# Head outputs computed with tokens on partitions, scaled by per-token deviations and added before one turn back

### What is the reference?

```python
a = tanh(einsum('ble,hde->blhd', emb, Wa_w) + Wa_b)          # B=4, L=512, E=D=128, H=8
bg = einsum('ble,hde->blhd', emb, Wb_w) + Wb_b
hs = scan over l of: h = a[l] * h + bg[l]
Dx = emb @ D_w.T + D_b
out = (einsum('blhd,hkd->blhk', hs, C_w) + C_b) * Dx[:, :, None, :]
out = (out - mean(out)) * rsqrt(var(out) + eps) * hn_g + hn_b      # over the 128 features of each head and token
sum_heads = (Dx + einsum('h,blhd->bld', head_w, out)) / 8
z = sum_heads @ Wout_w.T + Wout_b
u = z + layernorm(z) * norm_g + norm_b
h_out = u + gelu(u @ ffn1_w.T + ffn1_b) @ ffn2_w.T + ffn2_b
attn = h_out @ proj_w.T + proj_b
x = x + layernorm(attn)
x = x + layernorm(shared_expert(xn) + top-2-of-8 experts(xn))      # xn = layernorm(x)
```

### Which lines change?

The head product takes the states as the stationary tiles and C as the moving matrix, so its result has the tokens on partitions. Its bias comes from a small product with a pair of bias rows, and Dx is transposed once for each block. VectorE multiplies by Dx and takes the statistics from SBUF; GpSimd multiplies by gain and head weight, which are now a row along the free axis. The reciprocal deviation is a number per partition: for five of the eight heads VectorE multiplies by it and adds to the sum in one operation for each 128-token tile, for heads 1, 4 and 7 ScalarE multiplies and VectorE adds. The sum is turned back once by TensorE, in the same PSUM group as the part that holds the means. The deviations come in four parts of heads instead of two. The states, head results and scaled heads have rings of 4, 4 and 6 buffers in place of two sets of 8. In the last stage three of the four blocks are normalised by ScalarE, and one final addition goes to GpSimd. The list of steps is another one throughout, which is left out here.

```diff
-PARTS = [(0, 6), (6, H)]
-HH = len(PARTS)
+
+PARTS = [(0, 3), (3, 6), (6, 7), (7, H)]
+PACKS = [(0, 6), (6, H)]
+HH, HP = len(PARTS), len(PACKS)
+
+
+BY_ACT = [1, 4, 7]
...
+HS, HO, HG = 4, 4, 6
...
+        states, outs, gains = o_t[:, 0, 0:HS, :], o_t[:, 0, HS:HS + HO, :], o_t[:, 1, 0:HG, :]
+        dxd, sT = o_t[:, 1, HG, :], o_t[:, 1, HG + 1, :]
...
-        OWN = [(2, 5, 7)] * (B - 1) + [(1, 3, 5, 7)]
-
-        def adds(c, h=H):
-
-            return sum(k not in OWN[n] for n in range(c + 1) for k in range(H if n < c else h))
+        def o_bank_of(i):
+            return (pc, pt)[i % 2]
+
+        def part_of(h):
+            return next(k for k, (h0, h1) in enumerate(PARTS) if h0 <= h < h1)
...
-                for h in range(H):
-                    nc.gpsimd.tensor_scalar(out=hsel[:, h, :], in0=hstack, scalar1=con[:, C_HM + h:C_HM + h + 1],
-                                            scalar2=None, op0=ALU.mult)
-                nc.gpsimd.tensor_scalar(out=hsel[:, H, :], in0=hstack, scalar1=con[:, C_Q:C_Q + 1],
+                nc.gpsimd.tensor_scalar(out=hsel[:, :], in0=hstack, scalar1=con[:, C_Q:C_Q + 1],
                                         scalar2=None, op0=ALU.mult).then_inc(s_setup, 1)
 
             def x_stats(c):
                 wait(pool, xh, c)
                 rstd(rs_i[:, :], mv_i[:, :, :], nm_i[:, :] if c > 0 else None, var_i, c + 1, rstd_i)
 
+            def turn(c, h):
+                i = c * H + h
+                if i == 0:
+                    pool.wait_ge(s_grow, 17)
+                pool.wait_ge(o_sb, i + 1)
+                wait(pool, accd, i - HG + 1)
+                nc.gpsimd.tensor_tensor(out=tokens(gains[:, i % HG, :]), in0=tokens(outs[:, i % HO, :]),
+                                        in1=grow[:, h:h + 1, :].to_broadcast([P, T, P]), op=ALU.mult).then_inc(gained, 1)
+
             def h_var(c, k):
-                half = slice(PARTS[k][0] * T, PARTS[k][1] * T)
-                pool.wait_ge(o_bn, c * H + PARTS[k][1])
-                link(nc.gpsimd.tensor_scalar(out=ve_h[:, half], in0=st_h[:, half, 2], scalar1=1.0 / P, scalar2=EPS,
-                                             op0=ALU.mult, op1=ALU.add))
-                nc.gpsimd.tensor_tensor(out=rs_h[:, half], in0=ve_h[:, half], in1=mhalf[:, half],
+                h0, h1 = PARTS[k]
+                pool.wait_ge(o_bn, c * H + h1)
+                wait(pool, accd, (c - 1) * H + h1)
+                wait(pool, rq_sb, c * HP)
+                link(nc.gpsimd.tensor_scalar(out=ve_h[:, :, h0:h1], in0=st_h[:, :, h0:h1, 2], scalar1=1.0 / P,
+                                             scalar2=EPS, op0=ALU.mult, op1=ALU.add))
+                nc.gpsimd.tensor_tensor(out=rs_h[:, :, h0:h1], in0=ve_h[:, :, h0:h1],
+                                        in1=mhalf[:, 0:T * (h1 - h0)].rearrange("p (t h) -> p t h", t=T),
                                         op=ALU.pow).then_inc(rstd_h, 1)
-
-            def scale(c, h):
-                if h not in OWN[c]:
-                    pool.wait_ge(scaled, c * H + h + 1)
-                    if h == 0:
-                        pool.wait_ge(q_sum, c + 1)
-                    else:
-                        pool.wait_ge(summed, adds(c, h))
-                    nc.gpsimd.tensor_tensor(out=acc[:, c % 2, :], in0=acc[:, c % 2, :], in1=o_t[:, c % 2, h, :],
-                                            op=ALU.add).then_inc(summed, 1)
...
+            def dx_turn(c):
+                pe.wait_ge(dx_sb, c + 1)
+                wait(pe, o_sb, c * H)
+                transposes(pt, lambda t: dxd[:, tile(t)]).then_inc(dt_mm, 1)
+
             def head_out(c, h):
-                pe.wait_ge(scan, c * H + h + 1)
-                if h == 0:
-                    pe.wait_ge(dx_sb, c + 1)
-                    if c == 0:
-                        pe.wait_ge(s_nat, 16)
-                wait(pe, o_sb, c * H + h)
-                nc.tensor.matmul(pc[:, :], w_nat[:, NATIVE_AT["c", h, 0], :], o_t[:, c % 2, h, :],
-                                 start=True, stop=True).then_inc(c_mm, 1)
-
-            def turn(c, h):
-                pe.wait_ge(o_sb, c * H + h + 1)
-                if h == 0:
-                    wait(pe, rt_sb, c)
+                i = c * H + h
+                if i == 0:
+                    pe.wait_ge(s_nat, 16)
+                    pe.wait_ge(s_cb, 2)
+                if h == 1:
+                    pe.wait_ge(acc_sb, c + 1)
+                    pe.wait_ge(dt_sb, c + 1)
+                wait(pe, o_sb, i - 1)
+                dst = o_bank_of(i)
+                nc.tensor.matmul(tokens(dst[:, :]), hpick[:, h:h + 1].to_broadcast([2 * H, P]),
+                                 cb[:, :].unsqueeze(1).to_broadcast([2 * H, T, P]), start=True, stop=False)
+                pe.wait_ge(scan, i + 1)
+                for t in range(T):
+                    last = nc.tensor.matmul(dst[:, tile(t)], states[:, i % HS, tile(t)],
+                                            w_nat[:, NATIVE_AT["c", h, 0], :], start=False, stop=(t == T - 1))
+                last.then_inc(c_mm, 1)
+
+            def h_turn(c):
+                pe.wait_ge(rq_sb, (c + 1) * HP)
+                if c == B - 1:
+                    pe.wait_ge(a_sb, B * H)
+                    pe.wait_ge(b_sb, B * H)
                 else:
-                    pe.wait_ge(o_bn, c * H + h)
-                transposes(pt, lambda t: o_t[:, c % 2, h, tile(t)]).then_inc(ot_mm, 1)
-
-            def h_turn(c):
-                pe.wait_ge(rq_sb, c * HH + HH)
-                pe.wait_ge(o_bn, c * H + H)
-                transposes(pt, lambda t: rq[:, t, :]).then_inc(rq_mm, 1)
-
-            def scale(c, h):
+                    wait(pe, at_n, c)
+                transposes(bank(c, 0), lambda t: rq[:, t, :]).then_inc(rq_mm, 1)
+
+            def total(c):
+
                 k = beside(c)
-                if h == 0:
-                    pe.wait_ge(rt_sb, c + 1)
-                    if c == B - 1:
-                        pe.wait_ge(a_sb, B * H)
-                        pe.wait_ge(b_sb, B * H)
-                    else:
-                        wait(pe, at_n, c)
-                    if c == 0:
-                        pe.wait_ge(s_setup, 1)
-                    nc.tensor.matmul(odds[k][:, :], hsel[:, H, :], rTs[k][:, :], start=True, stop=True).then_inc(q_mm, 1)
-                elif h == 1:
-                    pe.wait_ge(q_sum, c + 1)
-                else:
-                    pe.wait_ge(scaled, c * H + h - 1)
-                nc.tensor.matmul(bank(c, h)[:, :], hsel[:, h, :], rTs[k][:, :], start=True, stop=True).then_inc(rb_mm, 1)
+                pe.wait_ge(rt_sb, c + 1)
+                if c == 0:
+                    pe.wait_ge(s_setup, 1)
+                nc.tensor.matmul(bank(c, 1)[:, :], hsel[:, :], rTs[k][:, :], start=True, stop=False)
+                pe.wait_ge(accd, (c + 1) * H)
+                for t in range(T):
+                    last = nc.tensor.matmul(bank(c, 1)[:, tile(t)], acc[:, c % 2, tile(t)], ident(),
+                                            start=False, stop=(t == T - 1))
+                last.then_inc(st_mm, 1)
 
             def bias_row(dst, k):
                 nc.tensor.matmul(dst[:, :].rearrange("p (t n) -> p t n", n=P), one3[:, :], r3[:, k, :].unsqueeze(1).to_broadcast([3, T, P]),
@@ -734,15 +773,11 @@
                 if c == 0:
                     pe.wait_ge(s_r3, 1)
                     pe.wait_ge(s_natb, 32)
-                pe.wait_ge(scaled, c * H + H - 1)
+                pe.wait_ge(rt_sb, c + 1)
                 bias_row(bank(c, 0), 0)
-                pe.wait_ge(whole, c + 1)
-                for t in range(T):
-                    nc.tensor.matmul(bank(c, 0)[:, tile(t)], o_t[:, c % 2, OWN[c][0], tile(t)],
-                                     w_nat[:, NATIVE_AT["wout", 0, 0], :], start=False, stop=False)
-                pe.wait_ge(summed, adds(c))
-                for t in range(T):
-                    last = nc.tensor.matmul(bank(c, 0)[:, tile(t)], acc[:, c % 2, tile(t)],
+                pe.wait_ge(sT_sb, c + 1)
+                for t in range(T):
+                    last = nc.tensor.matmul(bank(c, 0)[:, tile(t)], sT[:, tile(t)],
                                             w_nat[:, NATIVE_AT["wout", 0, 0], :], start=False, stop=(t == T - 1))
                 last.then_inc(z_mm, 1)
...
             def dx_start(c):
                 act.wait_ge(dx_mm, c + 1)
+                wait(act, dt_mm, c)
+                nc.scalar.activation(dxd, d_bank(c)[:, :], ACT.Identity, bias=col(D_B)).then_inc(dx_sb, 1)
+
+            def dx_turn(c):
+                act.wait_ge(dt_mm, c + 1)
                 wait(act, o_sb, (c - 1) * H)
-                wait(act, acc_sb, c - 1)
-                nc.scalar.activation(dx[:, c % 2, :], d_bank(c)[:, :], ACT.Identity, bias=col(D_B)).then_inc(dx_sb, 1)
-
-            def acc_start(c):
-                act.wait_ge(dx_sb, c + 1)
-                wait(act, z_mm, c - 1)
-                if c == 0:
```

(165 more changed lines are left out.)

122 lines of the change are left out of this document (61 added, 61 removed).

### What did one profiled run look like?

One profiled execution on the slowest core, in us unless ns is written; L12 is line 12 of the kernel. 1 busy time (PEld: TensorE's weight loads), 2 busy tenths in 40 slices (PEclk: granted clock), 3 DMA queues, 4 the chain that ended last, 5 costly groups with the idle time before them and its releaser, 6 DMA issues.

```text
span 333.2 us, 5821 instructions
## 1 busy us (share of the span) xinstructions
PE 287.9 (86%) x1608; PEld 214.3 (64%) x1608; DVE 214.0 (64%) x559; ACT 182.5 (55%) x416; POOL 190.6 (57%) x230
## 2 busy tenths in 40 slices
PE   0897898799987999999969997788999999999980
PEld 0664564556555576766857675665888899999330
DVE  2887899986889994689997469862554022222054
ACT  1575370485666347475325755484777178888011
POOL 4799676324745558564771847477727725545261
PEclk9999999999999899999989999999999999999996
DMA  6889980000000001000342111016423557664343
GB/s 187 267 286 409 404 314 0 3 0 0 0 2 1 0 16 50 0 0 12 99 123 80 49 50 31 10 46 195 126 87 109 159 148 207 197 161 126 119 163 96
DMA packets 23216, 36.08 MB, mean 108 GB/s; under 512 B 3614, under 2 KB 13186, under 8 KB 23058
## 3 DMA queue, kind: packets, MB, share of 16 engines
q1 hardware_dynamic: 20914, 31.49, 30.0%
q0 software_dynamic: 2272, 4.24, 3.7%
HBM read 21.82 MB, written 14.34 MB: 109 GB/s over the span
## 4 chain that ended last, share of the span: by engine, by line
PE 42%; DVE 23%; POOL 12%; issue 8%; DMA 6%; ACT 6%; SPq 1%; ACTq 0%; POOLq 0%; DVEq 0%
PE ps L868 9%; PE ps L888 8%; DVE o_t L1084 5%; DVE o_t L1162 4%; PE ps L654 3%; PE ps L769 3%; PE ps L648 3%; PE ps L695 3%; POOL x_rows L623 3%; DMA x_rows<-xrow,place_u 2%; PE ps L831 2%; PE ps L650 2%; PE ps L649 2%; POOL hsel L562 2%; DVE o_t L1090 1%
## 5 line engine op out<-in xcount | busy, mean ns | idle before, releaser
L632 POOL DMA_INDIRECT y_rows<-b_y,xs x39 | 39.1, 1002 | 32.8 <-ACT b_y L1058 27.6
L1050 ACT ACTIVATE b_g<-ps,par 128x128 f32<-128x128 f32 x156 | 44.4, 368 | 15.6 <-PE ps L868 15.4
L1162 DVE TENSOR_TENSOR_SCAN o_t<-a_t,b_t 128x512 f32<-128x512 f32 x32 | 42.6, 1335 | 6.3 <-ACT b_t L984 6.0
L648 PE MATMUL ps<-xT_hi,w_hi 128*128 128x512 f32 x72 | 37.7, 523 | 6.2 <-ACT b_t L984 2.9
L1084 DVE TENSOR_TENSOR b_yb<-ps,bdn 128x128 f32<-128x128 f32 x39 | 11.3, 291 | 48.4 <-PE ps L888 47.8
L888 PE MATMUL ps<-e_dn,b_g 128*128 x312 | 41.7, 277 | 0.3 <-issue 0.2
L868 PE MATMUL ps<-bx,w_raw 128*128 128x128 f32 x312 | 41.8, 277 | 0.2 <-DVE bx L1352 0.2
L888 PEld LDWEIGHTS ps<-e_dn,b_g 128*128 128x128 f32 x312 | 38.5, 192 | 2.0 <-issue 1.6
L868 PEld LDWEIGHTS ps<-bx,w_raw 128*128 128x128 f32 x312 | 38.1, 191 | 1.7 <-issue 1.1
L586 POOL TENSOR_TENSOR acc<-acc,o_t 128x512 f32<-128x512 f32 x19 | 26.2, 1381 | 21.5 <-DVE o_t L1084 20.3
L984 ACT ACTIVATE b_t<-ps,par 128x512 f32<-128x512 f32 x32 | 21.9, 686 | 26.2 <-PE ps L650 26.0
(11 more groups left out here) (240 smaller groups left out, 583.0 us busy)
## 6 DMA issues: line engine op xcount, KB each, us to landing
w_raw<-weights SPq DMA_DIRECT2D x45, 256.0 KB, 2.9
x_rows<-blank SPq DMA_DIRECT2D x16, 520.0 KB, 7.0
xs<-x_rows SPq DMA_DIRECT2D x39, 65.0 KB, 2.0
e_dn<-native SPq DMA_DIRECT2D x1, 2048.0 KB, 11.2
o_t<-y_rows SPq DMA_DIRECT2D x4, 512.0 KB, 4.7
x_all<-emb SPq DMA_DIRECT2D x4, 256.0 KB, 7.1
out<-o_t SPq DMA_DIRECT2D x4, 256.0 KB, 2.3
w_nat<-native SPq DMA_DIRECT2D x1, 640.0 KB, 4.0
```

What stands on the lines that cost most here:

```text
L632: nc.gpsimd.indirect_dma_start(out=y_rows, out_offset=bass.IndirectOffsetOnAxis(ap=xs[:, s % XS, E:E + 1].bitcast(u32), axis=0), in_=b_y[: ...
L648: nc.tensor.matmul(dst, w_hi[:, w, :], x_hi, start=True, stop=False)
L1050: nc.scalar.activation(b_g[:, s % 2, tile(j)], u_bank(s)[:, tile(j)], ACT.Gelu_apprx_tanh, bias=par[:, bass.ds(e * F + (FC_B + F + j), 1)] ...
L1162: nc.vector.tensor_tensor_scan(out=o_t[:, c % 2, h, :], data0=a_t[:, h % 2, :], data1=b_t[:, h % 2, :], initial=0.0, op0=ALU.mult, op1=ALU ...
```

### What were the times without the change?

| what | value |
|---|---|
| time, median of 3 runs | 339.0 us (337.85 to 339.28) |
| profiled execution | 335.01 us, span 333.2 us |
| TensorE matmul busy | 287.9 us (86%) |
| VectorE busy | 214.0 us (64%) |
| ScalarE busy | 182.5 us (55%) |
| GpSimd busy | 190.6 us (57%) |

### Did it help?

The edit cost 2.8% of the run time.

The changed kernel took 347.09 us (median of 4, 345.86 to 347.78) against 338.43 us before: ratio 1.0276, 95% interval 1.0233 to 1.0319. It is 8.7 us slower, outside the range and on the other side. Its profiled execution took 347.78 us, span 345.9 us. That is the slowest of the four, and the profile before is of an execution of 335.01 us, faster than those that were timed: the two spans are 12.7 us apart, the medians 8.7.

The account below looks back on a forecast made before the run. It took VectorE as fullest in the attention part, TensorE as full only in the late experts. With VectorE's work about even and TensorE's saving not bounding, the order took some 7 us off 338.43: 332 us, range 322 to 345.

Parts of the forecast that it names:

- The price of the fused piece (347 ns): VectorE, attention part: 20 heads in four fused pieces of 347 ns each, 27.8 us gained in work.
- The price of the plain addition of two 128x512 tiles: VectorE, attention part: 9 additions lost (10.2 us) and 12 gained (13.6 us), at 1134 ns each.
- TensorE's work: Attention part: 14 us of transposes go, 1.8 us come for Dx, bias products cancel broadcasts; about 12 us less.
- That TensorE does not bound the attention part: From 60 to 100 us VectorE is the fullest engine, 33.07 of 40 us; TensorE's saving falls where it does not bound.
- the order: Each head added once its part has its deviation, expert tiles get room earlier; some 7 us off the end.
- mostly after 160 us: The gain of some 7 us was to come mostly from the stretch after 160 us.
- GpSimd would trade 26 for 43 us of wide work: 19 additions at 1381 ns become 32 multiplications of the same size: 18 us more, less about 7 for selectors.
- its strongest way to the other side: GpSimd slows VectorE's two-SBUF-input operations by a fifth in the attention part: 8 us more, 346 us; slower by over 0.5%: 0.28.

### Why was the prediction wrong?

**The main cause.** The forecast was 332 us; 347.1 were measured. GpSimd's multiplications are wide operations from SBUF, and beside them VectorE's operations with two SBUF inputs stand still: 13 of the 80 fused pieces (multiply by the deviation and add to the sum, 128x128) overlap a wide GpSimd operation and took 1253 ns in the mean, the other 67 took 346. The kernel with the multiplications left out took 324.9 us against 347.1; with multiplications of the same size put back, whose result nobody uses, 343.6; with equally long GpSimd work on six elements a partition in their place, 326.8. (All three leave out gain and head weight.) Between wide and narrow work lie 16.8 us, of which 14.2 remain where TensorE's mean clock was the same (340.6 us at 0.981 against 326.4 at 0.982). The change raises both sides of the collision: GpSimd goes from 19 wide additions to 32 wide multiplications, and VectorE's multiplication by the deviation, which read one input from PSUM (680 ns, 669 to 689 in the trace), becomes 80 fused pieces and 12 additions with two inputs in SBUF.

**The price of the fused piece (347 ns).** The forecast priced all 80 pieces at 347 ns each and put the collision with GpSimd at nothing in its sum. This term failed. The mean was 494 ns, so 80 pieces cost 11.8 us more than the sum had. The 347 came from pieces that had no wide GpSimd operation beside them. The price of the plain addition of two 128x512 tiles erred the other way (1134 ns forecast, 752 measured, 4.6 us for twelve): its nine samples before had mostly been hit, 1261 ns in the median with a minimum of 692. Both are the same operation with and without the collision, and a mean from one kernel isn't a property of the operation. The Trainium skill says in "SBUF — State Buffer", section "SBUF: two separate sides", that VectorE with two SBUF inputs and GpSimd reading SBUF share a port pair as a lock, held for the whole instruction, and that the loser blocks. The traces agree for the wide operation: one piece took 3364 ns for 320 at best, and four took 3.12 us beside two multiplications of 3.35 us. For the narrow one they show no such block: with 32 powers of 1.44 us the pieces took 352 ns. There the measurement decides, and the length of GpSimd's instruction is not what counts in this kernel. The block is not confined to operations with two inputs: a copy of 128x16 elements (one input, 0.17 us elsewhere) took 1.12 us beside a multiplication.

**TensorE's work.** The forecast had about 12 us less work for TensorE: transposes gone, and bias products set against broadcasts of the same price. This step failed as well. The transposes did go, but the head product became dearer: eight passes over four 128-token tiles take 1.09 us where two over 512 took 0.86, and the bias product takes 0.42 us where the broadcast that it was set against took 0.24. A head costs 0.42 + 1.09 = 1.51 us after and 0.86 + 0.44 + 0.24 = 1.54 before: 1 us saved over 32 heads. TensorE's busy time as a whole was 287.9 us before and 283.5 with the multiplications left out (297.3 in the changed kernel, part of it at half clock). That the bias product would cost 0.4 us could have been read before, since the row products with a bias of z and of the projection, built the same way, took 0.43 in the chain.

**That TensorE does not bound the attention part.** The forecast took VectorE for the fullest engine there (33.07 us busy of 40), though TensorE is busy for 35.70 in the same window. Wrong too, as far as the changed kernel shows it: with the 13.4 us of bias products left out the kernel took 336.4 us, 10.7 less. In the attention part the chain passes between VectorE and TensorE in turn, and a saving on either shows at the end.

**The clock, which the forecast did not have.** With VectorE late, TensorE stood idle for 2.8, 3.2 and 2.0 us around 45, 60 and 114 us, and its granted clock was half (1.2 GHz for 2.4) for 3.4, 17.1 and 10.2 us at those places. With 3.4 us more at 273 us that is 34.1 us up to the last expert tile, against 6.8 before. At half clock the head product took 2.01 us for 1.09. The timeline shows a blocked operation of VectorE ahead of each of the three gaps:

```profile
41.03 4.63 DVE L1145 SCALAR_TENSOR_TENSOR acc<-o_t,rs_h,acc 128x128 f32<-128x128 f32 x4
42.47 2.51 POOL L603 TENSOR_TENSOR o_t<-o_t,grow 128x512 f32<-128x512 f32 x2
47.72 1.08 PE L689 MATMUL ps<-con,o_t 128*128 128x128 f32 x4 [2.84 <-DVE o_t L1139]
...
60.70 1.27 POOL L557 TENSOR_TENSOR w_lo<-w_raw,w_hi 128x512 fp32r<-128x512 f32 x1 [3.92 <-ACT w_hi L958]
60.72 1.30 DVE L1139 TENSOR_TENSOR rq<-q_h,rq 128x24 f32<-128x24 f32 x1
61.93 1.29 POOL L603 TENSOR_TENSOR o_t<-o_t,grow 128x512 f32<-128x512 f32 x1
62.12 1.12 DVE L1266 CAST rq<-q_h 128x16 fp32r<-128x16 f32 x1
63.51 0.66 PE L689 MATMUL ps<-con,rq 128*128 128x128 f32 x4 [3.24 <-DVE rq L1139]
...
116.33 1.12 PE L689 MATMUL ps<-con,rq 128*128 128x128 f32 x4 [1.97 <-DVE rq L1139]
```

Ahead of the third stand the four pieces that took 3.12 us from 112.01 on. At 60 us even VectorE's operations on 128x24 and 128x16 elements, 0.18 and 0.17 us elsewhere, lasted until the GpSimd operation beside them had ended; one of these GpSimd operations, a subtraction of weights, is not among the new multiplications. With products that nobody uses in TensorE's gaps, one of four executions held the clock at 0.992 and took 338.0 us, 9.1 below the changed kernel's median. So some 9 us hang on the clock, as far as one execution can say. The page "TensorE: Matmul & The Clock Gate" of the Trainium skill, section "What's actually happening", says that recent activity of the array sets its clock between these two levels; the trace agrees in that each of the three falls came at one of the longest idle stretches of blocks 0 and 1. The fall is for the most part a consequence of the first cause, not a rival to it: with the multiplications left out and no fillers the mean clock was 0.985 to 0.992, with the narrow work 0.980 to 0.982, with the wide work 0.950 to 0.981. The prices above therefore overlap and must not be added.

**What was right.** The forecast's reason for a gain was the order: each head is added as soon as its deviation is there. The new structure has a gain in it: without the wide GpSimd work it took 324.9 us, and with the narrow work 326.8, 11 to 13 us below the kernel before. That is not the forecast's 7 us measured cleanly, since the kernel before carries its own 19 wide additions; how much of it is the order of the additions alone was not separated. Nor does it come mostly after 160 us, as forecast: without the multiplications the third z ended at 154.5 us (176.7 before). That GpSimd would trade 26 for 43 us of wide work was in the sum (26.2 and 43.3 measured). Its busy time as a whole rose by 23.0 us and not by 11, since the deviations in four parts cost more, but with the narrow work it was busy still longer (216.0 us for 213.6) and the kernel took 326.8 us. The forecast named the collision as its strongest way to the other side, at 346 us. The mechanism is the one that was measured; that the number came within 1.1 us is in part luck, since it is about the old time plus 8 us for slower operations (on the forecast's own 332 they would give 340), as if the new order were worth nothing, and had neither the half clock nor TensorE's unchanged work. The error was to treat the collision as the unlikely case and to leave it out of the sum.

**ScalarE's share** did not help: with VectorE multiplying and adding all eight heads the kernel took 343.4 us, 3.7 less. The reason stays open. What the trace shows is that 128 pieces lost hardly more to the collision than 80 did (12.3 and 11.8 us), as GpSimd's multiplications were the same 32.

### What carries over to other kernels?

Before moving elementwise work to GpSimd, count the operations beside it in which VectorE reads two SBUF operands, and price both from rows where the two overlap: look at minimum and maximum of the group, not at its mean. An operand in PSUM kept VectorE free of this (the product with Dx took 675 to 680 ns in the mean in every run), and turning it into an SBUF operand can be a cost even where the operation alone gets no longer. When a tile product is turned so that tokens lie on partitions, count passes and the bias product too: 1.09 + 0.42 us took back what the transposes had given.

### What was not expected of the hardware?

A GpSimd operation of 1.44 us on 128x6 elements beside VectorE's pieces cost them 6 ns in the mean (352 for 346), one of 1.37 us on 128x512 cost 141 (487 for 346): it is not the length of GpSimd's instruction alone that blocks VectorE. After the gap of 3.2 us at 60 us the clock stayed at half for 17 us, although TensorE then worked nearly without a pause; and identical programs with the same fillers ran at mean clocks from 0.958 to 0.992, with times 7.7 us apart; why is open. Nor does one gap decide it: the kernel before stood idle for 1.95 us at 214 us without a fall, and fell at 108.1 us after stops of 0.95 and 0.72.
